# First loads reordered, and a convolution's rows regrouped by TensorE transposes, in a two-layer mixture, state-space and attention network

### What is the reference?

```python
x = x + 0.5 * moe(layernorm(x))           # 8 experts, the best one per token, its gate
x = x + ssm(layernorm(x), ...)            # below
x = x + 0.5 * moe(layernorm(x))           # the same weights
x = x + 0.5 * mlp(layernorm(x)); x = x + attention(layernorm(x)); x = x + 0.5 * mlp(layernorm(x))

def ssm(x, ...):                          # S = 16 states, D = 128
    x_proj, z = split(layernorm(x) @ W_in.T + b_in)
    B_proj = x_proj @ W_B.T * dt.mean()                  # 2048 x 16
    x_mean = causal_conv(B_proj, kernel_from(A_log, dt)) # one kernel per state
    y = (x_mean @ W_C.T + D_skip * x_proj) * silu(z)
    return y @ W_out.T + b_out + x
```

### What does the change do?

The planner's estimates of landings and of some stages are changed, and it makes a new order from them. The loads of the opening are issued in another order; the gate scales wait in the plan for the gates of chunk 1 (they were unconditional); the biases of experts and output go to four partitions of a cleared tile (before: to all 128). `Ysb` is turned on TensorE twice, with a ScalarE copy behind each, to `by_state`, in which a partition is one of 8 tiles and one of 16 states; `W_C` comes as 8 zero-padded copies, one per tile place, in a load of its own. The skip term is a TensorE product with a diagonal matrix in the same PSUM bank as the mixing product, and `gated` reads that bank.

```diff
-LANDING = {"x0": 5, "x1": 12, "x2": 16, "x3": 17, "first": 6, "experts": 12, "rows": 11, "params": 18, "cols": 11, "ssm": 20, "mlp": 25}
+LANDING = {"x0": 3.8, "x1": 6.8, "x2": 9.5, "x3": 10.5, "first": 4.3, "experts": 8.5, "rows": 5, "params": 14, "cols": 4.5, "ssm": 17, "mlp": 23}
...
-              "scales": lambda: [(DVE, 500, [])]}
+              "scales": lambda: [(DVE, 500, [("in", "cols"), (DVE, ("gate", 0, 1))])]}
...
         def _(e):   # sync
             e.wait_ge(sem["x_in0"], 16)
+            e.dma_start(X[:, tile_rows(1), :], xin[:, tile_rows(1), :]).then_inc(sem["x_in1"], 16)
             e.dma_start(mw[:], dram["expert_wT"]).then_inc(sem["ld_experts"], 16)
-            e.dma_start(X[:, tile_rows(1), :], xin[:, tile_rows(1), :]).then_inc(sem["x_in1"], 16)
-            e.wait_ge(sem["ld_experts"], 16)
...
-            e.dma_start(wcT[:], dram["W_CT"]).then_inc(sem["ld_ssm"], 16)
-            e.wait_ge(sem["ld_ssm"], 80)
+            e.wait_ge(sem["ld_ssm"], 64)
+            e.dma_start(wc_tiles[:].rearrange("p j d -> p (j d)"), dram["W_CT"]).then_inc(sem["ld_mix"], 16)
...
-            def regroup():
-                b, f = place["toeplitz", 0]
-                e.wait_ge(read[b], f + 1)
-                for g in range(S // Q):
-                    e.dma_start(state_rows[Q * g:Q * (g + 1), :, :].rearrange("q j t -> j q t"), Ysb[32 * g:32 * g + NT, :, :]).then_inc(sem["y_rows"], 16)
-                e.wait_ge(sem["y_rows"], 16 * S // Q)
-                e.dma_start(xmT[:], state_rows.rearrange("s j t -> s (j t)")).then_inc(sem["regrouped"], 16)
...
         def _(e):   # gpsimd
-            e.memset(meanw[:], 1.0 / D)
+            e.memset(meanw[:], 1.0 / D).then_inc(sem["constants"], 1)
...
-            e.memset(krow[:], 0.0).then_inc(sem["constants"], 1)
+            e.memset(krow[:, :, 0:P - 1], 0.0)
+            e.memset(krow[:, :, 2 * P - 1:2 * P], 0.0).then_inc(sem["krow_clear"], 1)
...
         def _(e):   # scalar
-            e.wait_ge(sem["x_in0"], 16)
-            e.dma_start(rows[:, 0:BIAS_N], dram["rows"][:, 0:BIAS_N].broadcast_to((P, BIAS_N))).then_inc(sem["ld_rows"], 16)
+            e.dma_start(rows[:, 0:E], dram["rows"][:, 0:E].broadcast_to((P, E))).then_inc(sem["ld_rows"], 16)
+            e.dma_start(revidx[:].rearrange("p t e -> p (t e)"), dram["revidx"].broadcast_to((P, TPC * E))).then_inc(sem["ld_idx"], 16)
+            e.wait_ge(sem["bias_clear"], 1)
+            e.dma_start(rows[0:P:P // 4, E:BIAS_N], dram["rows"][:, E:BIAS_N].broadcast_to((4, BIAS_N - E))).then_inc(sem["ld_bias"], 16)
+            e.dma_start(partsel[:], dram["partsel"]).then_inc(sem["ld_idx"], 16)
             e.dma_start(cols[:], dram["cols"]).then_inc(sem["ld_cols"], 16)
-            e.dma_start(revidx[:].rearrange("p t e -> p (t e)"), dram["revidx"].broadcast_to((P, TPC * E))).then_inc(sem["ld_idx"], 16)
-            e.dma_start(steps[:], dram["steps"].broadcast_to((P, P + 1))).then_inc(sem["ld_idx"], 16)
-            e.dma_start(back[:], dram["back"]).then_inc(sem["ld_idx"], 16)
-            e.dma_start(partsel[:], dram["partsel"]).then_inc(sem["ld_idx"], 16)
+            e.dma_start(steps[:], dram["steps"].broadcast_to((P, P + 1))).then_inc(sem["ld_steps"], 16)
+            e.dma_start(back[:], dram["back"]).then_inc(sem["ld_steps"], 16)
...
+            def tokens_out():
+                b, f = place["tokens", 0]
+                e.wait_ge(filled[b], f + 1)
+                e.activation(by_token[:].rearrange("p j (g q) -> p q g j", q=Q), psum[:, b, :].rearrange("p (q g j) -> p q g j", q=Q, j=J2)[:, :, :, 0:NT],
+                             ACT.Copy).then_inc(read[b], 1)
+
+            def spread_out():
+                b, f = place["spread", 0]
+                e.wait_ge(filled[b], f + 1)
+                e.activation(by_state[:].rearrange("p n t -> p (n t)"), psum[:, b, 0:NT * S], ACT.Copy).then_inc(read[b], 1)
...
         def _(e):   # vector
+            e.memset(rows[:, E:BIAS_N], 0.0).then_inc(sem["bias_clear"], 1)
...
-            def skip(c):
-                b, f = place["mixc", c, 0]
-                e.wait_ge(filled[b], f + 1)
-                e.scalar_tensor_tensor(YT[:, c, :], XP[:, tokens(c)], col("D_skip"), psum[:, b, :], ALU.mult, ALU.add).then_inc(read[b], 1)
+            def diag():
+                e.wait_ge(sem["ld_first"], 32)
+                e.wait_ge(sem["ld_cols"], 16)
+                e.tensor_scalar(diag_skip[:], ident[:], col("D_skip"), None, ALU.mult).then_inc(sem["diag"], 1)
...
             def gated(c):
-                e.scalar_tensor_tensor(YT[:, c, :], YT[:, c, :], 0.5, ZS[:, tokens(c)], ALU.mult, ALU.mult).then_inc(sem["y2"], 1)
+                e.scalar_tensor_tensor(YT[:, c, :], psum[:, b, :], 0.5, ZS[:, tokens(c)], ALU.mult, ALU.mult).then_inc(read[b], 1)
...
         def _(e):   # tensor
+            def tokens_in():
+                for q in range(Q):
+                    i = e.transpose(psum[:, b, tcol(q)], Ysb[:, q, :], ident[:])
...
+            def spread():
+                for n in range(NT * S // P):
+                    i = e.transpose(psum[:, b, tcol(n)], by_token[:, P // S * n:P // S * (n + 1), :], ident[:])
...
+            def skip(c):
+                e.matmul(psum[:, b, :], diag_skip[:], XP[:, tokens(c)], start=True, stop=False)
...
             def mixc(c):
-                e.matmul(psum[:, b, :], wcT[:], xmT[:, tokens(c)], start=True, stop=True).then_inc(filled[b], 1)
+                for t in range(TPC):
+                    n, at = divmod(TPC * c + t, P // S)
+                    i = e.matmul(psum[:, b, tcol(t)], wc_tiles[:, at, :], by_state[:, n, :], start=False, stop=t == TPC - 1)
+                i.then_inc(filled[b], 1)
```

More of the change, by code:

```diff
@@ L258, in stage_jobs @@
         return {"logits": lambda: [(SCA, 630, [(PE, ("turn", ("moe1", "moe2")[a[0]], a[1]))], 0, [("turn", ("moe1", "moe2")[a[0]], a[1], 0)]),
-                                   (PE, 1400, [(SCA, key)])],
+                                   (PE, 950, [(SCA, key)])],
                 "bias": lambda: [(DVE, 320, [(PE, ("logits", *n))], 0, [("logits", *n, 0)])],
@@ L277, in stage_jobs @@
     if stage == "residual":
-        return [(GPS, 3300, [(DVE, ("apply", "inner", *a))])]
+        return [(GPS, 4300, [(DVE, ("apply", "inner", *a))])]
     if stage in ("affine", "proj", "zgate", "bscale", "mixc", "skip", "gated", "ssmout"):
@@ L284, in stage_jobs @@
                 "bscale": lambda: [(DVE, 1100, [(PE, ("zgate", c)), (SCA, ("zgate", c)), (SCA, ("rate_clip",))], 0, [("zgate", c, 0)])],
-                                "mixc": lambda: [(PE, 900, [(SPQ, ("regroup",))])],
-                "skip": lambda: [(DVE, 760, [(PE, ("mixc", c))], 0, [("mixc", c, 0)])],
-                "gated": lambda: [(DVE, 760, [(DVE, ("skip", c)), (DVE, ("bscale", c))]), (PE, 1600, [(DVE, key)] + [(SCA, ("ebias", r)) for r in range(EBIAS)])],
+                "mixc": lambda: [(PE, 950, [(SCA, ("spread",)), (PE, ("skip", c))])],
+                "skip": lambda: [(PE, 880, [(PE, ("toeplitz",)), (SCA, ("proj", c)), (DVE, ("diag",))])],
+                "gated": lambda: [(DVE, 760, [(PE, ("mixc", c)), (DVE, ("bscale", c))], 0, [("skip", c, 0)]), (PE, 1600, [(DVE, key)] + [(SCA, ("ebias", r)) for r in range(EBIAS)])],
                 "ssmout": lambda: [(DVE, 700, [(PE, ("gated", c)), (GPS, ("residual", c))], 0, [("gated", c, 0)])]}[stage]()
@@ L291, in stage_jobs @@
         r, = a
-        return [(SCA, 1200, [(DVE, ("ebias", r - 1))] if r else [("in", "rows")])] + ([(DVE, 1400, [(SCA, key)])] if r + 1 < EBIAS else [])
+        return [(SCA, 1200, [(DVE, ("ebias", r - 1))] if r else [("in", "rows")])] + ([(DVE, 980, [(SCA, key)])] if r + 1 < EBIAS else [])
     if stage == "powers":
@@ L304, in stage_jobs @@
               "step_exp": lambda: [(SCA, 450, [("in", "cols")])],
-              "step_clip": lambda: [(DVE, 2400, [(SCA, ("step_exp",)), (SCA, ("decay_exp",)), (DVE, ("decay_exp",))])],
+              "step_clip": lambda: [(DVE, 300, [(SCA, ("step_exp",)), (SCA, ("decay_exp",)), (DVE, ("decay_exp",))])],
               "rate": lambda: [(DVE, 1600, [(SCA, ("step_exp",)), (DVE, ("step_clip",))])],
@@ L315, in stage_jobs @@
               "conv_out": lambda: [(PE, 1600, [(PE, ("toeplitz",)), (DVE, ("scan",))]), (SCA, 630, [(PE, key)], 0, [("toeplitz", 0)])],
-              "regroup": lambda: [(SPQ, 4500, [(SCA, ("conv_out",))], 2300)],
+              "diag": lambda: [(DVE, 130, [("in", "cols"), ("in", "first")])],
+              "tokens": lambda: [(PE, 460, [(SCA, ("conv_out",))]), (SCA, 400, [(PE, key)], 0, [key + (0,)])],
+              "spread": lambda: [(PE, 230, [(SCA, ("tokens",))]), (SCA, 350, [(PE, key)], 0, [key + (0,)])],
               "lowmax": lambda: [(DVE, 350, [(DVE, ("lowpart", n)) for n in range(NFC)]), (PE, 200, [(DVE, key)])],
               "lowflag": lambda: [(DVE, 150, [(PE, ("lowmax",))], 0, [("lowmax", 0)])],
-              "scales": lambda: [(DVE, 500, [])]}
```

(89 more changed lines are left out.)

### What does the profiler show before the change?

How to read it: one execution, slowest core, us unless ns; L and a number is a source line. 1 busy time by engine, 2 the same in 40 slices (tenths; PEclk the granted TensorE clock), 3 DMA queues, 4 the chain that set the end, 5 groups by cost and what they waited for, 6 DMA issues and landing times.

```text
span 892.2 us, 14677 instructions
## 1 busy us (share of the span) xinstructions
PE 831.2 (93%) x4876; PEld 430.4 (48%) x4876; DVE 634.5 (71%) x1490; ACT 522.8 (59%) x1080; POOL 204.1 (23%) x275
## 2 busy tenths in 40 slices
PE   3987899989798999999999999999999998889998
PEld 3644675567476554434333333333333322157776
DVE  3876379773845799988878988998888880037563
ACT  2655225476465353666544666664666677758675
POOL 2799428830352122031000000000000000013030
PEclk9998869999899999999978999999999999999999
DMA  6201320100026011211020000000000000000000
GB/s 193 70 1 48 112 67 24 49 4 2 1 84 168 33 46 49 51 32 33 15 68 1 15 1 14 12 4 15 1 1 1 2 1 1 0 2 2 25 3 24
DMA packets 20550, 28.46 MB, mean 32 GB/s; under 512 B 3753, under 2 KB 14777, under 8 KB 20025
## 3 DMA queue, kind: packets, MB, share of 16 engines
q1 hardware_dynamic: 18578, 26.49, 10.1%
q10 hardware_dynamic: 864, 0.73, 0.2%
q0 software_dynamic: 1024, 0.13, 0.1%
HBM read 19.98 MB, written 4.34 MB: 27 GB/s over the span
## 4 chain that ended last, share of the span: by engine, by line
PE 77%; DVE 7%; POOL 6%; ACT 3%; issue 3%; DMA 2%; POOLq 0%; SPq 0%; ACTq 0%; DVEq 0%
PE psum L1703 17%; PE psum L1814 16%; PE psum L1776 14%; PE psum L1797 13%; DVE mpart L1500 3%; ACT prob L1214 2%; PE psum L1682 2%; PE psum L1578 2%; PE psum L1760 2%; PE psum L1799 2%; PE psum L1778 1%; POOL rest L937 1%; POOL half L945 1%; POOL X L948 1%; PE psum L1559 1%
## 5 line engine op out<-in xcount | busy, mean ns | idle before, releaser
L1214 ACT ACTIVATE prob<-psum 128x512 f32<-128x512 f32 (+3 forms) x640 | 297.0, 538 | 180.7 <-PE psum L1797 94.2
L1500 DVE TENSOR_REDUCE mpart<-psum 128x1 f32<-128x512 f32 (+3 forms) x640 | 350.5, 602 | 56.8 <-PE psum L1776 32.2
L1814 PE MATMUL psum<-prob,vaug 128*9 128x512 f32 (+3 forms) x1280 | 155.5, 541 | 0.2 <-DVE cu L1527 0.2
L1703 PE MATMUL psum<-hidH,fw 128*128 128x512 f32 x288 | 118.1, 410 | 3.9 <-issue 3.4
L1703 PE MATMUL psum<-hidL,fw 128*128 128x512 f32 x288 | 114.7, 398 | 0.0
L1475 DVE TENSOR_TENSOR hidL<-fg,hidH 128x512 fp32r<-128x512 f32 x64 | 44.1, 691 | 61.6 <-ACT hidH L1175 61.6
L1776 PE MATMUL psum<-ks_early,qs_early 72*128 72x512 bf16 (+1 forms) x224 | 78.9, 376 | 4.8 <-issue 2.4
L1797 PE MATMUL psum<-qs_early,ks_early 74*128 74x512 bf16 (+3 forms) x224 | 76.1, 372 | 3.5 <-ACT prob L1214 1.4
L1776 PE MATMUL psum<-ks_early,qs_late 72*128 72x512 bf16 (+1 forms) x224 | 76.3, 359 | 0.5 <-DVE mpart L1500 0.5
L1797 PE MATMUL psum<-qs_late,ks_early 74*128 74x512 bf16 (+3 forms) x224 | 70.1, 359 | 3.4 <-ACT prob L1214 2.4
L984 POOL TENSOR_TENSOR hidL<-fg,hidH 128x512 fp32r<-128x512 f32 x24 | 31.2, 1300 | 150.3 <-ACT hidH L1148 150.2
(11 more groups left out here) (179 smaller groups left out, 1300.4 us busy)
## 6 DMA issues: line engine op xcount, KB each, us to landing
fraw<-in_mlp_w SPq DMA_DIRECT2D x11, 256.0 KB, 2.7
fw<-fraw SPq DMA_DIRECT2D x11, 256.0 KB, 2.4
qs_early<-part_rows SPq DMA_DIRECT2D x24, 96.0 KB
ks_early<-part_rows SPq DMA_DIRECT2D x6, 384.0 KB
qs_late<-part_rows SPq DMA_DIRECT2D x24, 96.0 KB
ks_late<-part_rows SPq DMA_DIRECT2D x6, 384.0 KB
rope<-in_rope SPq DMA_DIRECT2D x8, 256.0 KB, 3.6
part_rows<-qparts SPq DMA_DIRECT2D x12, 128.0 KB, 3.1
```

Of the source, the lines that this page charges most:

```text
L1214: e.activation(prob[:, slot, lo:CH], psum[:, b, lo:CH], ACT.Exp, scale=SCALE).then_inc(read[b], 1)
L1500: e.tensor_reduce(mpart[:, s % 2, hh, t, k:k + 1], psum[:, b, 0:n], AX.X, ALU.max).then_inc(read[b], 1)
L1703: m = e.matmul(psum[:, b, :], wt, act, start=i == 0, stop=i == n - 1)
L1814: i = e.matmul(psum[32 * hh:32 * hh + DK + 1, b, lo:CH], vaug[:, k, G * g + hh, :], prob[:, slot, lo:CH], start=k == 0, stop=last, skip_gr ...
```

### How fast was the old version?

| | us |
|---|---|
| median of three runs (lowest to highest) | 891.32 (890.66 to 895.94) |
| the profiled execution's own time | 894.02 |
| its span | 892.2 |
| PE / DVE / ACT / POOL busy over the span | 831.2 / 634.5 / 522.8 / 204.1 |
| 24 to 80 us (first experts, front of the state-space layer): POOL busy | 48.98 of 56 |
| 126 to 174 us (second experts): POOL / DVE busy | 35.17 / 38.81 of 48 |
| mean granted clock of TensorE | 0.965 |

### What did the forecast say?

The prediction took two stretches, the opening and the hand-over to the second expert layer, as short of work, not of an engine. It summed 891.3 - 9 (opening) - 9 (hand-over, net) = 873 us, range 864 to 884.

### Did it help?

Change in run time: -1.5%.

| | before | after |
|---|---|---|
| median, us (4 runs each; lowest to highest) | 892.84 (890.66 to 895.94) | 878.67 (875.99 to 880.17) |
| ratio, 95% interval | | 0.9851 (0.9815 to 0.9887) |
| the profiled execution's own time / its span | 894.02 / 892.2 | 875.99 / 874.2 |
| PE / DVE / ACT / POOL busy | 831.2 / 634.5 / 522.8 / 204.1 | 817.8 / 636.8 / 523.8 / 202.3 |
| mean granted clock | 0.965 | 0.982 |

The kernel is 14.2 us faster by the medians, 1.5% by the ratio. The two profiled executions lie 18.0 us apart, because one lies above the median of before and the other is the fastest of after; so the stages are compared by their starts, and the end is left to the medians.

The account below looks back on a forecast made before the run.

Parts of the forecast that it names:

- The DMA trips: Hand-over, `Ysb` copy to first mixing product: 7.3 us in two DMA trips become about 2.5; 4.8 us less.
- The clock and the DVE pass: Behind the hand-over: clock stays up, mixing and output products halve, one DVE pass per chunk goes; 5 to 7 us.
- The opening: Kernel start: statistics near 3.8 us instead of behind `cols` at 9.79, first expert product near 13.5; 9 us gained.
- The new loads: Opening: bias rows land near 4.5 us, bias passes end at 11 to 12, first expert product near 13.5.
- Weight checks: GpSimd's checks of 1.3 us each lose idle time at the hand-over, some move into the expert stage; 2 us back.
- The way to the other side, a low clock through the second expert layer: Second expert stage: short gaps drop clock to 0.50, 64 products double, 27 us against 18; about 900; slower 0.04.

Follow-up runs that it names:

- the opening alone: The whole change with the hand-over put back to DMA trips through DRAM and the skip on DVE; 890.24 us, ratio 0.9985 to the kernel before.

### Why was the prediction right in its stages, and too large in the opening?

The change made the kernel 14.2 us faster (892.84 to 878.67, ratio 0.9851 with an interval of 0.9815 to 0.9887); 18 us and 873 were predicted. The main cause is the hand-over from the convolution to the second expert layer: with that part of the change alone the kernel was 9.0 us faster. Most of it is TensorE's clock, which fell in the wait for the DMA: with nothing but that wait filled, the kernel before was 7.1 us faster. The opening gives the rest: with nothing but the gate scales moved, 5.5 us.

- *The DMA trips, 4.8 us predicted.* Right. From the end of the `Ysb` copy to the first mixing product 7.3 us passed before and 2.7 after; the gain is 4.6 us.
- *The clock and the DVE pass, 5 to 7 us predicted.* Right but for a little, 7.4 measured, and it is the clock. From the first mixing product to the first turn of the second expert layer the time went from 16.4 to 9.0 us, the granted clock from 0.52 to 1.00. In the kernel before, with nothing changed but ten more useless products that kept TensorE busy through the DMA wait, that stretch took 9.6 us and the kernel 885.72, 7.1 us less. That leaves about half a microsecond for the DVE passes and the new order. The Trainium skill, "TensorE: Matmul & The Clock Gate", Part 1, says that this clock is throttled by default and that activity releases it; the trace agrees, with 0.52 behind 2.38 us of idle and 1.00 where 0.19 us were left.
- *The opening, 9 us predicted, 5.7 measured.* This is the step that failed, and only in its size. The cause was right: DVE stood until 9.79 us at the gate scales. With only these moved in the kernel before, `conv_in` started at 90.38 (before 96.45, the whole change 90.73) and the kernel took 887.27 us, 5.5 less. But the sum was made to the wrong event. It took the first expert product, priced at 11 us earlier (8.9 measured), held that router and gates would be done by then too, and lowered the gain to 9 for a busy GpSimd. What the rest waits for is the first weighted sum, which needs the gates: with the scales moved alone the first product came 2.5 us later than with the whole change, and `conv_in` no later. The gates follow the first statistics by 13.3 us with the whole change (4.23 to 17.54), as by 13.1 before (10.14 to 23.27), so they came only 5.7 us earlier. In both kernels DVE does bias subtractions, statistics and normalizations of other chunks in between; after the change it also waits until 7.73 us for the first bias split, and subtracts it, ahead of the first normalization (9.12).
- *The new loads.* The prediction added their landing, the bias passes and the first product as if all had to come early. Beside the scales' place they gained nothing that shows: with the scales moved and none of the loads changed, `conv_in` started at 90.38, as above. Nor did the scales' place beside them: with the scales back in front of the whole change, the columns landed at 5.69 and the kernel took 877.59 us. The loads are a second cure for the same wait, not a second gain.
- *Weight checks, 2 us predicted as a loss.* About right in size, another in kind: 1.5 us were lost because ScalarE stood at a weight copy that waited for its DMA (3.00 us of idle) ahead of the `Ysb` copy, and 0.4 in the second expert layer. That the planner's order of the checks can cost more is what the trace of the opening alone suggests: there the last check ran at 168.65, behind the last expert sum, and of the 6.3 us that it was ahead at the first turn of the second expert layer 4.5 were gone by the first MLP product (890.24 us, ratio 0.9985).
- *The way to the other side, a low clock through the second expert layer.* It did not come: 1.00 there after, 0.99 before.

Up to the first MLP product the trace shows 15.8 of the 18 us; that it is not less is in part luck, as the hand-over gave about a microsecond more than predicted where the opening gave 3.3 less. The medians show 14.2, and their interval (10.1 to 16.5 us) holds 15.8; the part behind lasted 711.3 to 716.1 us in eight profiles, and what sets that spread was not tried.

### What carries over to other kernels?

Price an earlier start at the operation that everything behind it waits for, here the weighted sum with its gates, and not at the first product that moves. An idle wait of TensorE costs its own length and then, at the lower clock, the products behind it, where these are what the next stage waits for: test the second part first, by keeping TensorE busy through the wait, since ten useless products were worth 7.1 us here. On an engine that works in order, look for an early operation that waits for a late load and is needed much later: one dependency was worth 5.5 us.

### What did the runs show of the hardware that was not expected?

The lower clock came after short waits, and the length of the wait alone does not say how much of it. From the first mixing product to the first turn of the second expert layer, the kernel before ran at 0.52 behind 2.38 us of idle, and with the scales moved and the wait filled in part at 0.72 behind 1.48. But with the scales moved alone it ran at 0.63 behind 2.65 us, and with the opening alone at 0.63 behind 4.51:

```profile
103.60 2.04 PE L1661 MATMUL psum<-xmT,wcT 16*128 16x512 f32 x2 [2.65 <-DMA xmT<-state_rows]
```

```profile
103.60:117.40 13.80, 13.80 (x52) 8.88 (x53) 9.25 (x30) 1.26 (x2) 3.98 (x3) 0.63 0.40 128
```

```profile
105.66 5.32 PE L1665 MATMUL psum<-xmT,wcT 16*128 16x512 f32 x6 [4.51 <-DMA xmT<-state_rows]
```

```profile
105.70:119.50 13.80, 13.80 (x52) 8.82 (x53) 9.42 (x30) 1.26 (x2) 3.98 (x3) 0.63 0.39 126
```

In the trace of after TensorE was idle for 2.14 us at 82.5, and the stretch behind it, up to the `Ysb` copy, shows 1.00. With six runs, what else decides was not separated.

```profile
84.63 0.63 PE L1569 MATMUL psum<-ident,xn 128*128 128x128 f32 x4 [2.14 <-DVE xn L1286]
```

```profile
84.60:97.30 12.70, 11.59 (x142) 8.16 (x142) 4.41 (x7) 4.61 (x8) 7.33 (x7) 1.00 0.31 105
```

Nor did a low clock cost time everywhere. The 23 us that end at `conv_in` ran at 0.78 in before and at 0.96 after, and yet the way from the first weighted sum to `conv_in` is as long in both (69.9 and 70.2 us). GpSimd is busy for 20.9 and 21.3 us of the 23, so it is probably what limits this stage; no run tried that. Busy time of before, then of after:

```profile
73.40:96.40 23.00, 18.03 (x74) 11.32 (x72) 12.48 (x42) 7.72 (x15) 20.94 (x28) 0.78 0.23 69
```

```profile
67.70:90.70 23.00, 18.89 (x108) 13.28 (x107) 13.36 (x42) 9.91 (x21) 21.31 (x30) 0.96 0.24 70
```
